# Thirteen pairs of feature tiles of a dense layer as seven half-length block products, with the idle token chunks streamed through DRAM

### What does this kernel compute?

```python
x = layernorm(x + data @ (weight * block_mask).T + bias)      # layer 1
logits = x @ Wr.T                                             # 8 experts
w = top-2 of softmax(logits), renormalised
h = einsum('ti,eri->ter', x, A)                               # rank 16
lora = einsum('ter,te,eor->to', h, w, Bm) * 2.0
x = layernorm(x + x @ Wb.T + bias + lora)                     # layer 2
```

### What does the change do?

Layer 2 of chunks 0 and 1 now begins with four plain units (two tiles) and ends with eight (four tiles). Between them the 26 other feature tiles are taken in pairs. For a pair, the output is a 2x2 matrix of blocks (two tiles by two chunks), and the inner dimension is cut into two halves of 16 blocks. Instead of four units of 32 matmuls there are seven products of 16 matmuls, of sums or differences of halves of X and of halves of the two weight tiles, and DVE combines the products on eviction. The sums of X are formed once, partly in the space of chunks 2 and 3 and partly over halves of chunks 0 and 1, which are kept in DRAM; the sums of weights are formed for each pair, four on DVE and one on POOL, each of 128x2048 bf16. Chunks 2 and 3 pass through two small buffers in 16 pieces during the quads (load, normalise, low-rank matmuls, store), and six transfers of 2 MB bring X back at the end of the stage. The sums for the layer norms of the 52 units go to POOL. The statistics of chunks 2 and 3 are taken in units 131 and 132.

```diff
+HP = 2
+TP = 4
+QUADS = (KT - HP - TP) // 2
+KH = KT // 2
...
+M7, M2, M5, M3, M6, M1, M4 = range(7)
+NM = 7
...
-    u += [(1, n, tc) for tc in (0, 1) for n in range(GRP)]
-    u += [(1, n, tc) for n in range(GRP, KT) for tc in (0, 1)]
-    u += [(2, n, tc) for n in range(KT - DIR) for tc in (2, 3)]
+    u += [(1, n, tc) for tc in (0, 1) for n in range(HP)]
+    for k in range(QUADS):
+        n = HP + 2 * k
+        u += [(1, n + 1, 0), (1, n + 1, 1), (1, n, 0), (1, n, 1)]
+    u += [(1, n, tc) for n in range(KT - TP, KT) for tc in (1, 0)]
+    u += [(2, n, tc) for tc in (2, 3) for n in range(2)]
+    u += [(2, n, tc) for n in range(2, KT - DIR) for tc in (2, 3)]
...
+STATS = ((117, 0), (126, 1), (131, 3), (132, 2), (195, 0), (212, 1))
+STATS_PE = {117: (0, 16), 126: (1, 8), 195: (4, 16), 212: (5, 28)}
+STATS_DVE = {117: 0, 126: 1, 195: 4, 212: 5}
...
+PIECES = (0, 2, 2, 1, 2, 1, 2, 2, 1, 2, 1, 0, 0)
+PIECE_A, PIECE_B = {}, {}
+_j = 0
+for _k, _n in enumerate(PIECES):
+    if _n:
+        PIECE_A[_k] = _j
+    if _n == 2:
+        PIECE_B[_k] = _j + 1
+    _j += _n
+ROUTE_AT = {6: 2, 11: 3}
...
-POOL_SUMS = [i for i in range(117, 137) if i not in (129, 133)]
+POOL_SUMS = [i for i in range(117, QEND + 1) if i not in (129, 129 + HP)]
...
+        def half(tc, h):
+            o = (tc * KT + h * KH) * TW
+            return X[:, o:o + KH * TW]
+        a11, a12, a21, a22 = half(0, 0), half(0, 1), half(1, 0), half(1, 1)
+        sum5, sum2 = a12, a21
+        sum7, sum6, sum1 = half(2, 0), half(2, 1), half(3, 0)
+        spare = half(3, 1)
+        gst = [spare[:, i * 4 * TW:(i + 1) * 4 * TW] for i in range(2)]
+        c11, c12, c21, c22 = [
+            spare[:, (8 + 2 * i) * TW:(10 + 2 * i) * TW].bitcast(F32)
+            for i in range(4)]
+        buf0 = SS[:, 4 * TW:6 * TW].bitcast(BF16)
+        buf1 = ln[:, 2 * TW:4 * TW].bitcast(BF16)
...
+        def lo(tile):
+            return tile[:, 0:KH * 128]
+        def hi(tile):
+            return tile[:, KH * 128:KT * 128]
...
+            def sum_of_chunk_0():
+                g.wait_ge(s_unit, L1_UNITS + HP)
+                g.wait_ge(s_xs[0], 16)
+                g.wait_ge(s_x1, 16)
+                for p in range(4):
+                    c = slice(4 * p * TW, 4 * (p + 1) * TW)
+                    g.wait_ge(s_as, p + 1)
+                    g.tensor_tensor(sum5[:, c], a11[:, c], a12[:, c], ALU.add
+                                    ).then_inc(s_s5, 1)
+            def sum_in_place(k):
+                g.wait_ge(s_t7, k + 1)
+                g.tensor_tensor(hi(tile_a(k)), hi(tile_a(k)), lo(tile_a(k)),
+                                ALU.subtract).then_inc(s_t4, 1)
...
+                if no == L1_UNITS + HP:
+                    sum_of_chunk_0()
+            while done < HP + 4:
+                load_w(1, done)
+                done += 1
+            for k in range(QUADS):
+                first = Q0 + 4 * k + 1
+                sum_in_place(k)
+                nxt = KT + HP + 2 * (k + 2)
+                load_w((nxt + 1) // KT, (nxt + 1) % KT)
+                sums(first)
+                sums(first + 1)
+                load_w(nxt // KT, nxt % KT)
+                sums(first + 2)
+                sums(first + 3)
+                done += 2
...
+            last = NM * (QUADS - 1)
+            sy.wait_ge(s_m, last + M2 + 1)
+            fetch(1, 0, s_xres[3])
+            sy.wait_ge(s_m, last + M5 + 1)
+            fetch(0, 1, s_xres[2])
+            for r in range(2):
+                sy.wait_ge(s_gs[r], 16 * 8)
+            fetch(2, 0, s_r[0][0])
+            sy.wait_ge(s_m, last + M6 + 1)
+            fetch(2, 1, s_r[0][1])
+            sy.wait_ge(s_m, last + M1 + 1)
+            fetch(3, 0, s_r[1][0])
+            sy.wait_ge(s_evict, QEND)
+            sy.wait_ge(s_lr, 16)
+            fetch(3, 1, s_r[1][1])
...
+            def low_rank_piece(j):
+                tc, p = 2 + j // 8, j % 8
+                if p == 0:
+                    t.wait_ge(s_g, tc)
+                t.wait_ge(s_x1, 32 + 2 * j + 2)
+                for q_ in range(4):
+                    kt = 4 * p + q_
+                    xs = gst[j % 2][:, q_ * TW:(q_ + 1) * TW]
+                    mm = t.matmul(ph_[:, :], at[:, kt * ER:(kt + 1) * ER], xs,
+                                  start=(kt == 0), stop=(kt == KT - 1))
+                if p == 7:
+                    mm.then_inc(s_h, 1)
+                for q_ in range(4):
+                    kt = 4 * p + q_
+                    xs = gst[j % 2][:, q_ * TW:(q_ + 1) * TW]
+                    mm = t.matmul(plog[32 * q_:32 * q_ + 32, :],
+                                  wrt[:, kt * E:kt * E + 32], xs,
+                                  start=(p == 0), stop=(p == 7))
+                mm.then_inc(s_lr, 1)
+            def quad(k):
+                a, b = tile_a(k), tile_b(k)
+                terms = {M7: (sum7, buf1, bms, 0), M2: (sum2, lo(a), bm(a), 1),
+                         M5: (sum5, hi(b), bm(b), 0), M3: (a11, lo(b), None, 0),
+                         M6: (sum6, buf1, bms, 1), M1: (sum1, buf0, None, 0),
+                         M4: (a22, hi(a), None, 0)}
+                for m in range(NM):
+                    j = NM * k + m
+                    if j < NB:
+                        t.wait_ge(s_evict, Q0 + j - NB + 1)
+                    else:
+                        t.wait_ge(s_mf, j - NB + 1)
+                    if m == M7:
+                        t.wait_ge(s_t7, k + 1)
+                        t.wait_ge(s_bm, k + 1)
+                    if m == M3:
+                        t.wait_ge(s_t3, k + 1)
+                    if m == M6:
+                        t.wait_ge(s_t6, k + 1)
+                    if m == M1:
+                        t.wait_ge(s_t1, k + 1)
+                    if m == M4:
+                        t.wait_ge(s_t4, k + 1)
+                    x, w, v, c = terms[m]
+                    for kt in range(KH):
+                        if k == 0 and kt % 4 == 0:
+                            if m == M7:
+                                t.wait_ge(s_as, kt // 4 + 1)
+                            if m == M2:
+                                t.wait_ge(s_as, 12 + kt // 4 + 1)
+                            if m == M5:
+                                t.wait_ge(s_s5, kt // 4 + 1)
+                        mm = t.matmul(mbank(j)[:, :],
+                                      w[:, kt * 128:(kt + 1) * 128],
+                                      x[:, kt * TW:(kt + 1) * TW],
+                                      start=(kt == 0),
+                                      stop=(v is None and kt == KH - 1))
+                    if v is not None:
+                        mm = t.matmul(mbank(j)[:, :], v,
+                                      g_t[:, c * TW:(c + 1) * TW],
+                                      start=False, stop=True)
+                    mm.then_inc(s_m, 1)
+                    if m == M2 and k - 1 in PIECE_B:
+                        low_rank_piece(PIECE_B[k - 1])
+                    if m == M2 and k in ROUTE_AT:
+                        by_token(ROUTE_AT[k])
+                    if m == M3 and k in ROUTE_AT:
+                        expand(ROUTE_AT[k])
+                    if m == M1 and k in PIECE_A:
+                        low_rank_piece(PIECE_A[k])
...
+                    if tc == 1:
+                        stats(2, 3)
...
                     mm = t.matmul(bank[:, :], wblk(tile_no(ph, n), kt),
                                   xt(tc, kt), start=(kt == 0),
                                   stop=(ph == 0 and kt == KT - 1))
                     if routed and i == routed[1] and kt == 16:
-                        by_token(routed[0])
-                    if routed and i == routed[1] + 1 and kt == 8:
+                        if routed[0] == 1:
+                            stats(3, 2)
+                        else:
+                            by_token(0)
+                    if routed and i == routed[1] and kt == 24:
+                        if routed[0] == 1:
+                            by_token(1)
+                    if routed and i == routed[1] + 1 and kt == 12:
                         expand(routed[0])
-                    if i + 1 in STATS_AT and kt == STATS_KT.get(i + 1, 16):
-                        k = STATS_AT.index(i + 1)
-                        stats(k, k % 4)
+                    if i + 1 in STATS_PE and kt == STATS_PE[i + 1][1]:
+                        k = STATS_PE[i + 1][0]
+                        stats(k, STATS[k][1])
...
+            def half_sum(dst, x, y, op):
+                for p in range(4):
+                    c = slice(4 * p * TW, 4 * (p + 1) * TW)
+                    v.tensor_tensor(dst[:, c], x[:, c], y[:, c], op
+                                    ).then_inc(s_as, 1)
+            def weight_sum_7(k):
+                for i in (KT + HP + 2 * k, KT + HP + 2 * k + 1):
+                    v.wait_ge(s_w[SLOT[i]], 16 * LOADS[i])
+                if k:
```

(201 more changed lines are left out.)

200 lines of the change are left out of this document (137 added, 63 removed).

### What did one profiled run look like?

How to read it: one execution, slowest core, us unless ns; L and a number is a source line. 1 busy time by engine, 2 the same in 40 slices (tenths; PEclk the granted TensorE clock), 3 DMA queues, 4 the chain that set the end, 5 groups by cost and what they waited for, 6 DMA issues and landing times.

```text
span 1947.4 us, 25439 instructions; the slowest of 8 cores (1937.8 to 1947.4 us)
## 1 busy us (share of the span) xinstructions
PE 1866.7 (96%) x8712; PEld 848.9 (44%) x8712; DVE 994.4 (51%) x1393; ACT 209.9 (11%) x353; POOL 155.1 (8%) x251
## 2 busy tenths in 40 slices
PE   1698999999999999999999999999999999999997
PEld 0243444444444444444444444444444444444443
DVE  3323655545555455566864877233234666642224
ACT  0000100000000000001101010010001001000025
POOL 2400000000000000003312000000000000000000
PEclk9899999999999999999999999999999999999989
DMA  9999988888888888898957544443547999986937
GB/s 145 175 190 178 138 130 109 107 117 125 112 108 113 125 118 104 121 180 181 177 148 131 98 94 88 82 92 75 97 97 123 198 211 184 198 160 103 115 95 286
DMA packets 163775, 264.32 MB, mean 136 GB/s; under 512 B 54784, under 2 KB 120576, under 8 KB 151872
## 3 DMA queue, kind: packets, MB, share of 16 engines
q0 software_dynamic: 30320, 154.48, 49.0%
q1 hardware_dynamic: 69840, 75.68, 21.7%
q10 hardware_dynamic: 63488, 32.55, 7.3%
HBM read 333.98 MB, written 58.72 MB: 202 GB/s over the span
## 4 chain that ended last, share of the span: by engine, by line
PE 84%; DMA 7%; another core or an unknown queue 2%; ACTq 2%; DVE 2%; SPq 1%; issue 1%; POOL 0%; ACT 0%; DVEq 0%; POOLq 0%
PE pm L625 77%; PE pm L657 3%; DMA X<-xk 2%; DMA ovA<-mask 2%; ACTq L1020 2%; DMA X<-ovB 1%; PE ph L527 1%; PE pm L561 1%; DMA ovB<-X 1%; SPq L459 1%; DVE bs L684 1%; PE plog L533 0%; POOL X L373 0%; PE pstA L511 0%
## 5 line engine op out<-in xcount | busy, mean ns | idle before, releaser
L625 PE MATMUL pm<-X,wt 128*128 128x512 bf16 x7232 | 1582.3, 379 | 3.5 <-DVE wt L706 3.5
L625 PEld LDWEIGHTS pm<-X,wt 128*128 128x128 bf16 x7232 | 707.1, 98 | 858.0 <-issue 9.1
L736 DVE SCALAR_TENSOR_TENSOR stg<-pm,bat,ovB 128x512 bf16<-128x512 f32 x120 | 90.1, 751 | 325.3 <-PE pm L625 254.3
L1009 ACT ACTIVATE sq<-stg 128x512 f32<-128x512 bf16 x192 | 121.0, 630 | 1249.1 <-DVE stg L736 871.6
L758 DVE TENSOR_TENSOR S<-S,sq 128x512 f32<-128x512 f32 x222 | 153.7, 692 | 43.9 <-ACT sq L1009 24.7
L684 DVE TENSOR_REDUCE bs<-ovA 128x2 f32<-128x2048 bf16 x64 | 143.5, 2279 | 29.0 <-DMA ovA<-mask 29.0
L740 DVE SCALAR_TENSOR_TENSOR stg<-pm,bft,X 128x512 bf16<-128x512 f32 x64 | 47.9, 750 | 173.5 <-PE pm L561 165.9
L751 DVE TENSOR_TENSOR S<-S,stg 128x512 f32<-128x512 f32 x168 | 116.4, 693 | 29.1 <-DVE stg L736 19.4
L596 PE MATMUL pm<-X,wt 128*128 128x512 bf16 x256 | 62.2, 407 | 55.8 <-DMA X<-xk 37.4
L740 DVE SCALAR_TENSOR_TENSOR ovB<-pm,bft,X 128x512 bf16<-128x512 f32 x56 | 42.0, 750 | 139.5 <-PE pm L561 113.0
L363 POOL DMA_DIRECT2D wt<-wb x63 | 33.8, 536 | 792.0 <-PE pm L561 762.5
(11 more groups left out here) (112 smaller groups left out, 519.9 us busy)
## 6 DMA issues: line engine op xcount, KB each, us to landing
wt<-wb POOLq DMA_DIRECT2D x63, 1056.0 KB, 10.5
ovA<-mask POOLq DMA_DIRECT2D x64, 512.0 KB, 8.4
wt<-w POOLq DMA_DIRECT2D x27, 1024.0 KB, 15.3
X<-xk POOLq DMA_DIRECT2D x32, 512.0 KB, 53.4
ovB<-X SPq DMA_DIRECT2D x512, 32.0 KB, 7.1
rdr<-stg ACTq DMA_DIRECT2D x128, 128.0 KB, 8.4
X<-rdr SPq DMA_DIRECT2D x32, 512.0 KB, 10.6
out<-ovA SPq DMA_DIRECT2D x64, 256.0 KB, 8.8
```

The source lines that it names most:

```text
L625: mm = t.matmul(bank[:, :], wblk(tile_no(ph, n), kt), xt(tc, kt), start=(kt == 0), stop=(ph == 0 and kt == KT - 1))
L736: v.scalar_tensor_tensor(dst, bank, bat[:, n:n + 1], xres[i % NXR], ALU.add, ALU.add).then_inc(s_evict, 1)
L1009: sc.activation(sq[i % NSQ][:, :], src, AF.Square).then_inc(s_sq, 1)
```

### How long did it take before?

| what | value |
|---|---|
| device time, median of 3 runs | 1960.37 us (1943.74 to 1960.96) |
| span of the profiled execution, slowest core | 1947.4 us (cores: 1937.8 to 1947.4) |
| PE busy | 1866.7 us, 96% |
| DVE busy | 994.4 us, 51% |
| POOL busy | 155.1 us, 8% |
| chain that ended last | PE 84%, DMA 7% |
| one DVE eviction in layer 2, 128x512 | 750 ns |
| one 128x512 addition on POOL | 1154 to 1264 ns |

### What was expected?

PE was taken to bound the stage that changes. 45.5 us saved, less 22 at the start and 4 in the quads, gave about 19 us less: 1941 us, range 1922 to 1966.

### Did it help?

Change in run time: +3.1%.

The changed kernel took 2024.32 us (median of 4 runs, 1999.42 to 2046.51) against 1953.9 us for the kernel before beside it: 1.031 times as long, interval 1.021 to 1.041. Forecast were 1941 us. Three of the four runs (1999.42 to 2026.33 us) were fast, and the ratio is of those; the fourth, 2046.51 us, is the profiled one and slow: its cores 4 and 5 had a mean granted clock of 0.81 from 1460 to 1560 us (core 1: 1.00) though PE was busy all the time, and came to unit 195 about 19 us late by it.

What follows compares the result with a forecast made beforehand.

Steps and rivals of the forecast that it cites:

- the 19 us that were forecast: Whole kernel: 45.5 us saved on PE, less 22 at the start and 4 in the quads, about 19 us less.
- 13 pairs save 208 matmuls, 45.5 us: Products on PE: a pair takes 112 matmuls instead of 128, so 13 pairs remove 208, at 0.219 us each, 45.5 us.
- The start loses 22 us: Start of layer 2: PE stalls 9 us for chunk 1's low-rank part, then 7, 4 and 2 us behind DVE's string.
- A 2048-element sum costs 1.15 us: A bf16 sum on DVE: in no row, between 0.8 and 2.4 us, taken as 1.15 us.
- A quad with two pieces costs DVE 26 us against 27.6 on PE: Quads: DVE's sums 4.8, evictions 9, normalising 10.5, waits 1.5 us fit within PE's time; 4 us lost where routing falls too.
- The slower case that was named: Strongest way to a slower kernel: sums at 2.4 us, six two-piece quads losing 4 us each, start 17 more, about 1982 us.
- Nothing is lost at the transfers at the end: End of the stage: nothing was added for the transfers there.

### Why was the prediction wrong?

Three words first: a quad is the seven products of one pair of tiles, a piece one of the 16 parts in which chunks 2 and 3 are normalised during the quads, and DVE's half sums are the sums of halves of X, 2048 elements each, that the first quad needs.

**The main cause.** The change raises POOL's busy time from 155 to 377 us, and while POOL adds two tensors in SBUF, DVE's instructions with two operands in SBUF have to wait. With POOL's additions of layer 2 narrowed to 8 elements, and the work of PE, DVE and ACT kept, the kernel took 1935.65 us instead of 1996.29, 60.6 us less. Without the change the kernel took 1943.16 us (all three with plain copies in place of the 224 transposing transfers of the last part). So the hold-up is larger than the whole loss of 53.1 us there, and without it the change would have been 7.5 us faster: a gain, but not the 19 us that were forecast. With POOL's additions of 2048 bf16 elements alone narrowed the kernel took 1953.12 us, with its additions for the layer norms alone 1971.36. It is DVE that was held up, and not a result of POOL that came late: in the changed kernel, on core 1 from 975 to 1480 us, PE waited for DVE alone, and DVE waited for POOL once, 1.5 us.

How it looks in the trace of the changed kernel, core 1: DVE's sum of two half tiles of weights at the start of quad 6 (start, duration).

```profile
1226.70 7.96 DVE L1138 TENSOR_TENSOR ln<-wt 128x2048 bf16<-128x2048 bf16 x1 [2.17 <-PE pm L821]
```

The timeline of POOL beside it:

```profile
1225.98 1.26 POOL L522 TENSOR_TENSOR SS<-SS,sq 128x512 f32<-128x512 f32 x1
1227.20 1.14 POOL L518 TENSOR_TENSOR SS<-SS,stg 128x512 f32<-128x512 f32 x1
1228.31 1.25 POOL L522 TENSOR_TENSOR SS<-SS,sq 128x512 f32<-128x512 f32 x1
1229.53 4.04 POOL L539 TENSOR_TENSOR wt<-wt 128x2048 bf16<-128x2048 bf16 x1
```

An instruction that needs 1.22 us by itself takes 7.96 us; it ends 1.1 us after the last of four POOL instructions, none of which was slowed. The same sum took 7.57 us in quads 1 and 12. The Trainium skill, page "SBUF — State Buffer", section "SBUF: two separate sides", says that DVE and POOL share a pair of ports under an exclusive lock: a DVE instruction with two SBUF inputs needs it against a POOL instruction that reads SBUF, whichever starts first has it for its whole instruction, and the other is blocked. The trace agrees that such instructions exclude each other, but DVE was passed over here for three POOL instructions that started after it. Elsewhere the two took turns, as in the first eight half sums: four of them took 5.1 us each beside POOL's four additions of 5.0, which take 4.0 alone.

The groups of the same core from 1000 to 1455 us show which instructions suffer (mean ns behind the comma):

```profile
L1138 DVE TENSOR_TENSOR ln<-wt 128x2048 bf16<-128x2048 bf16 x13 | 39.2, 3017 | 13.7 <-PE pm L821 12.9 <-DVE X L1113 0.9
L1151 DVE TENSOR_TENSOR SS<-wt 128x2048 bf16<-128x2048 bf16 x13 | 37.7, 2898 | 0.0
L1113 DVE TENSOR_TENSOR X<-ln,SS 128x1024 bf16<-128x1024 f32 x16 | 29.2, 1828 | 1.7
...
L1113 DVE TENSOR_TENSOR X<-ln,pstA 128x1024 bf16<-128x1024 f32 x17 | 20.8, 1222 | 1.8
...
L1130 DVE TENSOR_TENSOR ln<-wt 128x2048 bf16<-128x2048 bf16 x13 | 15.8, 1216 | 0.0
...
L1207 DVE SCALAR_TENSOR_TENSOR X<-pm,bft,X 128x512 f32<-128x512 f32 x13 | 9.7, 742 | 0.0
```

The same line L1113, the second half of the normalising, takes 1.22 us when its shift lies in PSUM (pstA: chunks 1 and 2), though 11 of these 17 lay for more than half of their time beside an addition on POOL, and 1.83 us when it lies in SBUF (SS: chunk 3); with POOL narrowed the latter took 1.23 us too. The evictions of L1207 (pm is PSUM) all lay beside an addition on POOL and kept their 0.74 us. The sums of L1130 lay beside none and took 1.22 us as well. This fits with where the time went: quads 2 to 5, in which chunk 2 is normalised, took 26.3 to 27.6 us, PE's pace, though POOL did the same work in them; the quads 6 to 10, with chunk 3, took 28.1 to 40.8. With the normalising of the pieces narrowed to 8 elements and POOL whole, quads 7 to 10 fell to 26.3 to 27.6 us and the kernel to 1965.43 us. That the place of the shift makes the difference between the two groups of quads is argued from this and not shown by a run of its own.

The forecast, point by point:

- *13 pairs save 208 matmuls, 45.5 us.* Right: at 0.216 us each, 44.9 us. The quads take the time of their 116 matmuls and 1.3 us for each piece wherever PE is fed; the low-rank work in 16 pieces costs 2.8 us more than in two lumps.
- *The start loses 22 us: 9 at the low-rank part of chunk 1, 7 at the second statistics, 4 at the expansion, 2 at the last half sum.* The mechanism was right, the size of one term was not. With POOL narrowed, PE loses 19 us up to the first product (waits of 9 us at the low-rank part of chunk 1, 3 at the second statistics and 2 at the expansion; the other 5 us are mostly longer matmuls behind the waits) and 2 us at the last half sum, within quad 0. In the changed kernel it loses 35 and 10 us. The second statistics alone waited 19 us where 7 were forecast, because eight half sums took 24.6 us instead of 9.2 beside POOL's four sums of 5 us.
- *A 2048-element sum costs 1.15 us.* Right when alone: 1.22 us. Of the four weight sums that DVE forms for each pair, two took 3.0 and 2.9 us in the mean in the changed kernel, one 1.5 and one 1.2.
- *A quad with two pieces costs DVE 26 us against 27.6 on PE, and about 4 us are lost in all.* This is the step that failed. With POOL narrowed all quads together took 355 us, 7 more than their matmuls need; in the changed kernel 406, 58 more. DVE's work was counted as if POOL, whose busy time the change more than doubles, ran beside it for nothing; the waiting for POOL, put at nothing, was worth 60.6 us over the start and the quads. The slower case that was named, sums that take 2.4 us by themselves, was also not this one: alone they took 1.22.
- *Nothing is lost at the transfers at the end.* True of the changed kernel, where the delay gave them time. With POOL narrowed PE comes to the end of the stage earlier and waits 4.7 us for the halves of X fetched from DRAM.

The balance between the two marks, from the first low-rank part to the statistics within unit 195: 44.9 us saved, 34.8 lost at the start, 58.2 in the quads, 2.8 by the pieces, together 50.9; measured were 51.0 (567.7 against 516.7 us).

**What is left open.** By the medians the changed kernel was 70.4 us slower than the one before, but only 53.1 us when both used plain copies instead of transposing transfers. The other 17 us come from single cores: in two of the other three runs, too, one core stood at 2020 or more and the rest at 1983 to 2006. In the profiled run the part behind the statistics of unit 195 took 498 us on core 5, 483 to 489 on cores 0, 2 and 7, and 460 to 464 on the other four. The other 19 us of core 5's excess over core 1 came before, with the lower clock of cores 4 and 5. The transfers of core 5, which stood at 2044.7 us, from 1690 to 1800 us (count, size, median us from issue to landing):

```profile
out<-ovA SPq DMA_DIRECT2D x19, 256.0 KB, 22.3
stg<-udr SPq DMA_DIRECT2D x19, 128.0 KB, 16.4
X<-ovB ACTq DMA_TRANSPOSE x41, 16.7
```

The same for core 1, which stood at 1991.6 us:

```profile
out<-ovA SPq DMA_DIRECT2D x26, 256.0 KB, 8.3
stg<-udr SPq DMA_DIRECT2D x22, 128.0 KB, 8.0
X<-ovB ACTq DMA_TRANSPOSE x63, 8.1
```

These transfers of core 5 took two to three times as long, and DVE waited 70 us for output buffers from 1690 to 1850 us. On core 0, whose clock before had been like core 1's, they took 14.0, 11.9 and 13.5 us. With plain copies no core showed it, so the transposes have a part in it; why they did this more often after the change was not settled. A kernel that keeps chunk 3's scale and shift in PSUM was not tried, nor was one that leaves the additions on DVE.

### What carries over to other kernels?

Work moved to POOL is not free for DVE: count an addition on POOL as time in which DVE's instructions with two operands in SBUF are held up. An operand in PSUM is worth a try for DVE's busiest instructions where POOL works beside them; here it kept single instructions at their speed, but no kernel was run with it as the only change. When a change trades PE time for DVE and POOL time, add the two engines' two-operand work up as one string before comparing it with PE. An estimate from the times alone: in a quad with two pieces of chunk 3, POOL's eight sums and one difference take 13.7 us, DVE's four weight sums 4.9 and the normalising 9.8, together 28 us against 27.6 on PE; with chunk 2, whose normalising does not join the string, it is 19 us. Where DVE feeds PE with little slack, an idle PE also loses clock, so the loss is more than the wait: behind a wait of 6.9 us the granted clock was 0.50, and 16 matmuls took 6.18 us instead of 3.62.

### What did the runs show of the hardware?

A dense bf16 sum of 2048 elements took 1.22 us on DVE alone, as long as one of 1024 elements in float32, and 4.0 us on POOL. One such DVE instruction was held for 7.96 us while POOL ran back-to-back instructions at their own speed (4.04 us for 2048 elements); what decides between that and taking turns was not settled. Where they took turns, both durations grew: to 5.1 and 5.0 us with bf16 on both, to 2.2 and 2.2 us with bf16 on DVE and float32 on POOL, and in float32 on both from 1.22 to 2.10 us on DVE and from 1.26 to 2.23 us on POOL:

```profile
1255.20 1.28 DVE L1110 TENSOR_TENSOR ln<-X,SS 128x1024 f32<-128x1024 bf16 x1
1256.59 2.10 DVE L1113 TENSOR_TENSOR X<-ln,SS 128x1024 bf16<-128x1024 f32 x1
```

POOL's instruction beside them started at 1255.37 us and ended at 1257.60. The ends fit with each one waiting for the other engine's instruction to end and then running at its own speed: DVE's first ends at 1256.48, POOL's 1.1 us later, DVE's second 1.1 us after that.

The Trainium skill, page "VectorE: DVE Perf Modes", section "Rules for kernel authors", gives a sum of two dense bf16 tensors twice the rate of the plain one; the 1.22 us against 1.22 us for half as many float32 elements agree with that.
